# Strassen's seven products in the two binary layers of a transformer block, with the weight sums on VectorE

**Trace summary.** One profiled execution on the slowest core, in us unless ns is written; L12 is line 12 of the kernel. 1 busy time (PEld: TensorE's weight loads), 2 busy tenths in 40 slices (PEclk: granted clock), 3 DMA queues, 4 the chain that ended last, 5 costly groups with the idle time before them and its releaser, 6 DMA issues.

```text
span 1723.6 us, 19013 instructions; the slowest of 8 cores (1722.0 to 1723.6 us)
## 1 busy us (share of the span) xinstructions
PE 1658.4 (96%) x7824; PEld 748.4 (43%) x7824; DVE 456.3 (26%) x443; ACT 356.1 (21%) x381; POOL 326.9 (19%) x278
## 2 busy tenths in 40 slices
PE   4999999789899999999999999999999999999998
PEld 1444444334334444444444444444444444444443
DVE  3349999799740000000000111000000000000010
ACT  0247776566400000000000001330000000000000
POOL 3205556356100000000011114870000000001010
PEclk8999999899999999999999999999999999999999
DMA  9833244221351111111132343440111111123141
GB/s 199 139 104 49 38 68 65 34 37 32 114 180 37 37 37 37 37 37 39 47 91 68 120 136 80 68 61 25 37 45 41 37 37 37 37 61 110 61 144 40
DMA packets 48660, 116.67 MB, mean 68 GB/s; under 512 B 5312, under 2 KB 21824, under 8 KB 48448
## 3 DMA queue, kind: packets, MB, share of 16 engines
q1 hardware_dynamic: 22944, 75.60, 13.9%
q0 software_dynamic: 23328, 31.47, 11.9%
q10 hardware_dynamic: 2304, 8.39, 1.4%
HBM read 113.36 MB, written 16.78 MB: 76 GB/s over the span
## 4 chain that ended last, share of the span: by engine, by line
PE 76%; DVE 10%; issue 7%; DMA 3%; POOL 2%; ACT 1%; DVEq 0%; ACTq 0%; POOLq 0%; SPq 0%
PE ps L420 64%; PE ps L344 5%; DVE mem L659 4%; DVE bnd L654 2%; DMA wkp_sb<-w_kp 2%; PE ps L406 2%; PE ps L322 2%; POOL w L771 2%; DVE n L646 1%; PE ps L314 1%; PE ps L371 1%; DVE wo_sb L677 1%; DVE wo_raw L682 1%; DVE xntm L598 0%; PE ps L401 0%
## 5 line engine op out<-in xcount | busy, mean ns | idle before, releaser
L420 PE MATMUL ps<-h_sb,kr 128*128 128x512 f16 x5120 | 1108.1, 380 | 4.2 <-DVE kr L725 4.2
L420 PEld LDWEIGHTS ps<-h_sb,kr 128*128 128x128 fp8e4 x5120 | 501.3, 98 | 610.8 <-issue 8.2
L435 ACT ACTIVATE h_sb<-ps,tcols_sb 128x1024 f16<-128x1024 f32 x128 | 142.4, 1113 | 1041.5 <-PE ps L420 829.8
L725 DVE TENSOR_SCALAR kr<-kr 128x1024 int32<-128x1024 int32 x80 | 62.8, 791 | 1001.4 <-DMA kr<-k1t 798.8
L805 POOL TENSOR_TENSOR accb<-accb,xr 128x1024 f32<-128x1024 f32 x16 | 37.5, 2345 | 1059.9 <-DMA xr<-x_fm 1059.9
L344 PE MATMUL ps<-xn_sb,w 128*128 128x512 f16 x1024 | 230.6, 381 | 8.0 <-POOL w L771 5.7
L771 POOL TENSOR_TENSOR w<-k0r 128x1024 fp8e4<-128x1024 fp8e4 x64 | 150.1, 2348 | 102.4 <-DMA k0r<-k0b 60.0
L344 PEld LDWEIGHTS ps<-xn_sb,w 128*128 128x128 fp8e4 x1024 | 99.0, 98 | 135.0 <-issue 20.3
L371 PE MATMUL ps<-xn_sb,kq_sb 128*128 128x512 f16 x512 | 117.4, 384 | 1.8 <-ACT xn_sb L454 1.8
L798 POOL TENSOR_TENSOR ret_sb<-mem 128x512 bf16<-128x512 f32 x32 | 50.1, 1566 | 153.8 <-DVE mem L662 153.8
L371 PEld LDWEIGHTS ps<-xn_sb,kq_sb 128*128 128x128 bf16 x512 | 50.0, 99 | 61.3 <-issue 4.2
(11 more groups left out here) (78 smaller groups left out, 548.5 us busy)
## 6 DMA issues: line engine op xcount, KB each, us to landing
kr<-k1t SPq DMA_DIRECT2D x64, 512.0 KB, 3.7
xt<-x_tm SPq DMA_DIRECT2D x16, 512.0 KB, 11.5
k0r<-k0t POOLq DMA_DIRECT2D x64, 128.0 KB, 2.7
k0r<-k0b POOLq DMA_DIRECT2D x64, 128.0 KB, 2.8
acc_d<-ob SPq DMA_DIRECT2D x8, 1024.0 KB, 5.7
kr<-k2t SPq DMA_DIRECT2D x16, 512.0 KB, 5.3
accb<-acc_d SPq DMA_DIRECT2D x16, 512.0 KB, 5.8
xr<-x_fm SPq DMA_DIRECT2D x16, 512.0 KB, 7.0
```

The costliest lines, as they stand in the source:

```text
L420: mm = e.matmul(ps[:, half * 512:half * 512 + 512], lhsT=w[:, kc, :], rhs=h[:, kc, half * 512:half * 512 + 512], start=(kc == 0), stop=(kc ...
L435: e.activation(out, bank(key), AF.Relu, scale=scale).then_inc(drained[U[key][1]], 1)
L725: e.tensor_scalar(w, w, 7, PM1, op0=ALU.logical_shift_left, op1=ALU.bitwise_xor).then_inc(r_kr, 1)
```

**Starting point.**

- time, median of 3 runs: 1726.62 us (1725.67 to 1727.33)
- time of the profiled execution: 1725.14 us
- its span on the slowest core: 1723.6 us
- TensorE matmul, busy: 1658.4 us (96%)
- VectorE, busy: 456.3 us (26%)
- ScalarE, busy: 356.1 us (21%)
- GpSimd, busy: 326.9 us (19%)
- mean granted TensorE clock of the cores: 0.985 to 0.990

**Reference program.**

```python
xn = _layernorm(x)                                    # [1, 16384, 1024]
return x + attn(xn) + ffn(xn)                         # attn: phase memory over chunks of 64, D = 1024

def ffn(x, k0, k1, k2, s0, s1, s2):                   # FEATURES = (4096, 4096, 1024)
    def dense(kernel_bool, x):
        return x @ where(kernel_bool, 1.0, -1.0)
    h = s0 * dense(k0, concatenate([x, -x]))          # k0 [2048, 4096]
    h = relu(h) * 2
    h = s1 * dense(k1, h)                             # k1 [4096, 4096]
    h = relu(h) * 2
    return s2 * dense(k2, h)                          # k2 [4096, 1024]
```

**Change tried.** The second and third layer are computed in pairs. A pair joins output chunk j of the lower half of the features with chunk j of the upper half; the inputs are split in halves of 16 chunks and the 1024 tokens in halves of 512. A group has 16 pairs in layer two and 4 in layer three. A pair's eight products of 16 matmuls become seven, P1 to P7, in the Winograd form of Strassen's scheme, on four sums of weights and four sums of activations (T1 to T4). P1, P6, P7 and P4 run on in one PSUM bank, P5 and P3 in another; between two of them ScalarE copies the bank out, or VectorE adds it to a copy (`combine`). The four weight sums of a pair, fp8 of 2048 elements a partition each, are formed on VectorE (`weight_sums`), from bytes coded in one buffer of three quarters and one of one quarter (`code`). Activations of layer two go to DRAM and come back (`store_h2`, `reload_h2`), all but the first quarter and the last chunk; T1 to T4 (`sum_t1` to `sum_t4`) are formed on VectorE at the start of each layer. The residual x is added by an accumulating DMA in place of GpSimd. The order on VectorE is that of `period`.

```diff
+NP = 20
+BANK_OF = {"P1": 0, "P6": 0, "P7": 0, "P4": 0, "P2": 1, "P5": 2, "P3": 2}
+def is_l1(i):
+    return i % NP < 16
...
+def pe_order():
+    for gr in range(2):
+        i0 = NP * gr
+        yield "P1", i0
+        yield "P5", i0
+        for i in range(i0, i0 + NP - 1):
+            yield "P3", i
+            yield "P2", i
+            yield "P6", i
+            yield "P1", i + 1
+            yield "P7", i
+            yield "P5", i + 1
+            yield "P4", i
+        i = i0 + NP - 1
+        if gr == 0:
+            yield "P3", i
+            yield "P2", i
+            yield "P6", i
+            yield "l0", 0
+            yield "P7", i
+            yield "l0", 1
+            yield "P4", i
+            for n in range(2, 32):
+                yield "l0", n
+        else:
+            yield "P6", i
+            yield "P2", i
+            yield "P7", i
+            yield "P3", i
+            yield "P4", i
...
+    for what, i in pe_order():
+        if what == "l0":
+            b = 2 * ((3, 3)[i] if i < 2 else (i - 2) % 4)
+            use(("l0", 1, i), b, b + 1)
+        else:
+            use((what, i), BANK_OF[what] + 3 * (i % 2))
...
-        def layer(name, gr, m, h, below):
-            key = (name, gr, m)
-            n = kr_n[key]
-            e.wait_ge(r_kr, n + 1)
+        def product(nm, i):
+            gr, first, l1 = i // NP, i % NP in (0, 16), is_l1(i)
+            layer = 0 if l1 else 1
+            if nm in ("P1", "P2"):
+                e.wait_ge(r_code, 2 * i + 1)
+            elif nm == "P4":
+                e.wait_ge(r_code, 2 * i + 2)
+            elif nm in ("P5", "P6"):
+                e.wait_ge(r_s12, 2 * i + (1 if nm == "P5" else 2))
+            else:
+                e.wait_ge(r_s34, 2 * i + (1 if nm == "P7" else 2))
+            key = (nm, i)
             ps = take(e, key)
-            w = kr[n % NKR][:].bitcast(FP8)
-            for half in range(2):
-                for kc in range(32):
-                    if m == 0 and half == 0 and (kc == 0 or kc >= 28):
-                        emptied(e, (below, gr, max(kc, 27)))
-                    mm = e.matmul(ps[:, half * 512:half * 512 + 512], lhsT=w[:, kc, :],
-                                  rhs=h[:, kc, half * 512:half * 512 + 512], start=(kc == 0), stop=(kc == 31))
+            w = weights(nm, i).rearrange("p (k n) -> p k n", k=16)
+            for kc in range(16):
...
+                if first and nm in ("P5", "P6", "P7", "P4") and (gr, layer, kc) in sums_at:
+                    r = {"P5": r_t1, "P6": r_t2, "P7": r_t3, "P4": r_t4}[nm]
+                    e.wait_ge(r, sums_at[gr, layer, kc])
+                mm = e.matmul(ps, lhsT=w[:, kc, :], rhs=operand(nm, i, kc),
+                              start=(kc == 0 and nm in ("P1", "P2", "P5")),
+                              stop=(kc == 15), skip_group_check=True)
             mm.then_inc(filled[U[key][1]], 1)
...
+        for what, i in pe_order():
+            if what == "l0":
+                layer0(1, i)
+            else:
+                product(what, i)
...
+        def copy_out(nm, i):
+            key = (nm, i)
+            full(e, key)
+            e.activation(XT[{"P1": "X1", "P5": "X5", "P6": "X2"}[nm], i % 2][:], bank(key),
+                         AF.Identity).then_inc(drained[U[key][1]], 1)
...
-        def signs(n):
-            e.wait_ge(d_kr[n % NKR], 16 * (n // NKR + 1))
-            w = kr[n % NKR][:].bitcast(I32)
-            e.tensor_scalar(w, w, 7, PM1, op0=ALU.logical_shift_left, op1=ALU.bitwise_xor).then_inc(r_kr, 1)
+        def code(i):
+            g = parity(i)
+            e.wait_ge(d_wg[g], 16 * (sum(parity(j) == g for j in range(i)) + 1))
+            w = wg[g][:].rearrange("p a n -> p (a n)").bitcast(I32)
+            e.tensor_scalar(w, w, 7, PM1, op0=ALU.logical_shift_left, op1=ALU.bitwise_xor).then_inc(r_code, 1)
+            e.wait_ge(d_w22[i % 3], 16 * (i // 3 + 1))
+            w = w22[i % 3][:].bitcast(I32)
+            e.tensor_scalar(w, w, 7, PM1, op0=ALU.logical_shift_left, op1=ALU.bitwise_xor).then_inc(r_code, 1)
+        def weight_sums(i):
+            g, i_prev = parity(i), before(i)
+            e.wait_ge(r_code, 2 * i + 2)
+            if i_prev is not None:
+                full(e, ("P7", i_prev))
+            if i == NP + 1:
+                full(e, ("l0", 1, 31))
+            e.tensor_tensor(ws[g][:, 1, :], wg[g][:, 0, :], wg[g][:, 2, :], op=ALU.subtract,
+                            saturate=False).then_inc(r_s34, 1)
+            e.wait_ge(r_s34, 2 * i + 1)
+            e.tensor_tensor(wg[g][:, 2, :], wg[g][:, 2, :], w22[i % 3][:], op=ALU.add, saturate=False).then_inc(r_s12, 1)
+            if i_prev is not None:
+                full(e, ("P6", i_prev))
+            e.wait_ge(r_s12, 2 * i + 1)
+            e.tensor_tensor(ws[g][:, 0, :], wg[g][:, 2, :], wg[g][:, 0, :], op=ALU.subtract,
+                            saturate=False).then_inc(r_s12, 1)
+            if i_prev is not None:
+                full(e, ("P3", i_prev))
+            e.wait_ge(r_s12, 2 * i + 2)
+            e.tensor_tensor(ws[g][:, 2, :], wg[g][:, 1, :], ws[g][:, 0, :], op=ALU.subtract,
+                            saturate=False).then_inc(r_s34, 1)
...
+        def sum_t1(gr, layer, kc0, kc1):
...
+            b12 = h1[:, kc0:kc1, 512:1024]
+            e.tensor_tensor(b12, b12, b11, op=ALU.subtract).then_inc(r_t1, 1)
+        def sum_t2(gr, layer, kc0, kc1):
...
+            e.tensor_tensor(T2s[:, kc0:kc1, :], h1[:, 16 + kc0:16 + kc1, 512:1024], h1[:, kc0:kc1, 512:1024],
+                            op=ALU.subtract).then_inc(r_t2, 1)
+        def sum_t3(gr, layer, kc0, kc1):
...
+            e.tensor_tensor(T3s[:, kc0:kc1, :], T2s[:, kc0:kc1, :], b11, op=ALU.subtract).then_inc(r_t3, 1)
+        def sum_t4(gr, layer, kc0, kc1):
...
+            e.tensor_tensor(T4s[:, kc0:kc1, :], h1[:, 16 + kc0:16 + kc1, 0:512], T2s[:, kc0:kc1, :],
+                            op=ALU.subtract).then_inc(r_t4, 1)
+        def combine(nm, i):
+            key = (nm, i)
+            if is_l1(i):
+                x = XT[{"P2": "X1", "P3": "X2", "P7": "X5"}[nm], i % 2]
+                emptied(e, ({"P2": "P1", "P3": "P6", "P7": "P5"}[nm], i))
+                full(e, key)
+                e.tensor_tensor(x[:], bank(key), x[:], op=ALU.add).then_inc(drained[U[key][1]], 1)
+                return
...
+            full(e, key)
+            e.scalar_tensor_tensor(a, bank(key), tcol("fin"), a, op0=ALU.mult,
+                                   op1=ALU.add).then_inc(drained[U[key][1]], 1)
...
+            if n == 13:
+                code(0)
+            if n in (17, 19, 21, 23):
+                if n == 17:
+                    emptied(e, ("l0", 0, 31))
+                sum_t1(0, 0, *sum_batches(0, 0)[(n - 17) // 2])
+            if n == 24:
+                weight_sums(0)
+            if n in (25, 27, 29):
+                if n == 25:
+                    full(e, ("o", 1, 7))
+                sum_t2(0, 0, *sum_batches(0, 0)[(n - 25) // 2])
...
+        def period(i):
+            gr, j = i // NP, i % NP
+            l1 = is_l1(i)
+            if j == 0:
+                if gr == 0:
+                    for b in sum_batches(0, 0):
+                        sum_t3(0, 0, *b)
+                code(i + 1)
+            if j == 15:
+                for b in sum_batches(gr, 1)[:2]:
+                    sum_t1(gr, 1, *b)
+            if not l1:
+                combine("P3", i)
+            combine("P2", i)
+            if j == 16:
+                for b in sum_batches(gr, 1):
+                    sum_t3(gr, 1, *b)
+            if j == 0 and gr == 0:
+                full(e, ("o", 3, 7))
+                for b in sum_batches(0, 0):
+                    sum_t4(0, 0, *b)
+            weight_sums(i + 1)
+            combine("P3" if l1 else "P6", i)
+            if j == 15:
+                for b in sum_batches(gr, 1)[2:]:
+                    sum_t1(gr, 1, *b)
+                for b in sum_batches(gr, 1)[:2]:
+                    sum_t2(gr, 1, *b)
+            if not is_l1(i + 1):
+                combine("P1", i + 1)
+            if j == 16:
+                for b in sum_batches(gr, 1):
+                    sum_t4(gr, 1, *b)
+            if j < NP - 2 and j != 15:
+                code(i + 2)
+            combine("P7", i)
+            if j == 15:
+                for b in sum_batches(gr, 1)[2:]:
+                    sum_t2(gr, 1, *b)
+            if not is_l1(i + 1):
+                combine("P5", i + 1)
+            if j == 15:
+                code(i + 2)
+            if not l1:
+                combine("P4", i)
         for gr in range(2):
+            i0 = NP * gr
+            if gr:
+                code(i0)
+                weight_sums(i0)
+                for kc0, kc1 in sum_batches(1, 0):
+                    emptied(e, ("l0", 1, 2 * kc1 - 1))
+                    sum_t1(1, 0, kc0, kc1)
+                    sum_t2(1, 0, kc0, kc1)
+                    sum_t3(1, 0, kc0, kc1)
```

(290 more changed lines are left out.)

101 lines of the change are left out of this document (41 added, 60 removed).

**Forecast.** The prediction took TensorE as the bound in the layers that change: 138 us of matmuls saved, 50 us given back in waits and added VectorE work, -88 us in sum, so 1638 us, range 1605 to 1682.

**Outcome.** New time over old: 0.9603, so faster.

The kernel takes 1657.95 us after the change and 1726.95 us before it: the ratio is 0.9603, with a 95% interval of 0.9592 to 0.9614, so 69 us or 4.0% are gained, where 88 us were forecast. The span of the profiled execution fell from 1723.6 to 1655.8 us.

A forecast was written before the change was run, and what follows sets the result against it.

The forecast's parts named there:

- The saving, 138 us: Layers two and three: seven half-size products for eight take 640 matmuls of 215.8 ns, 138 us, off TensorE's path.
- The period of layer two just fits: Each pair: VectorE's 12.5 to 13.9 us of work fits the four products, 13.8 us, between P2's end and P4's start.
- The 5 us booked for waits in all periods: Pair periods: 5 us in all booked for waits, as VectorE's work just fits.
- the entries into layer three: At each entry T2 delays P7's combine by 3 us, T3 and T4 the next P4 by 9: 24 us, both groups.
- The output projection, 9 us forecast: Output projection, where VectorE is already busy: 9 us lost.
- The first period, 4 us forecast: First period of the changed layers: 4 us lost.
- The first layer of group two, 8 us forecast: There GpSimd sets a pace of 3.8 us a chunk; new VectorE sums beside it cost 8 us.
- The strongest way to slower: Four fp8 sums take 16.9 us at 2.06 ns an element, every P4 waits about 7; near 1900 us; slower 0.05.

**Why the direction and the saving were right, and the gain was 20 us short.**

**The cause of the measured outcome.** TensorE bounds the second and third layer, and seven products for eight take 640 of its 5120 matmuls away. Taken away alone, in the kernel before, they are worth 139 us (1588.0 us). The change gains 69 us of them. Nearly all of the other 70 are given back where a weight sum or a sum of activations stands in VectorE's queue ahead of an operation that TensorE waits for: with the weight sums cut to 64 columns the kernel took 1596.22 us, so the whole sums cost 61.7 us. The remaining 8 us no run separates. Of the 61.7 us, 23.1 came from one place in the queue: with the P6 combine of layer three moved between the second and third sum, and no work taken away, the kernel took 1634.85 us.

**The saving, 138 us: right.** It was taken from the step of one matmul in the chain, 215.8 ns, not from the mean of one, 380 ns, in which the overlap is counted twice. In the inner of layer two the chain after the change is TensorE alone.

**The period of layer two just fits: right, at the low end.** The forecast gave VectorE 12.5 to 13.9 us of work, from the P2 combine to the P7 combine, within 13.8 us of products. The upper end follows from 2.6 us a weight sum. The lower one needs 2.26 us, which no row of the kernel before shows; the sums then took 2.28 to 2.29 us. VectorE's timeline of the kernel after the change, one period of layer two, from the P2 combine to the P7 combine:

```profile
603.68 0.69 DVE L974 TENSOR_TENSOR X<-ps,X 128x512 f32<-128x512 f32 x1 [11.69 <-PE ps L538]
604.29 2.28 DVE L911 TENSOR_TENSOR ws<-wg 128x2048 fp8e4<-128x2048 fp8e4 x1
...
615.48 0.69 DVE L974 TENSOR_TENSOR X<-ps,X 128x512 f32<-128x512 f32 x1
```

The P7 combine ends at 616.17 us, 12.49 us after the start of the P2 combine, and TensorE's P4 starts 1.06 us later, at 617.23. The 5 us booked for waits in all periods were not needed. How near the edge it is was shown by a fifth sum of the same length in 28 of these periods: P4 then waited 1.19 us each time and the kernel took 1702.06 us. The utilization would not have told: VectorE is busy for 60% of the span and idle for 11.69 us ahead of that P2 combine. The window from P6's start, behind P2, to P4's start (us, busy time and instructions of each engine, granted clock, DMA share, GB/s) tells it:

```profile
core 3: us, PE busy (x) PEld busy (x) DVE busy (x) ACT busy (x) POOL busy (x), PEclk, DMA share, GB/s
603.41:617.23 13.82, 13.82 (x66) 6.23 (x64) 12.17 (x9) 3.36 (x5) 0.00 (x0) 1.00 0.26 76
```

VectorE is busy for 12.17 of these 13.82 us.

**The step that failed: the entries into layer three, 24 us forecast, about 50 measured.** The forecast carried the order of layer two into layer three. It had T2 delay P7's combine by 3 us once a group; the trace shows a wait of 2.84 us, with the last parts of T1 ahead of that combine too. It had T3 and T4 delay a P4 by 9, once a group. A wait of 8.9 us is there, but ahead of P7 and for the P6 combine; its size agrees by chance. In layer two ScalarE empties P6's bank; in layer three VectorE does, behind all four sums, so each of the three layer-three periods with sums waits, not only the first: 34.3 us in six waits. Behind such a wait TensorE is also slower, which the forecast left out: 16 matmuls took 5.2 to 5.3 us for 3.62, some 10 us in the six. With the 5.7 us of the two waits for T2 that makes 50 us.

**The output projection, 9 us forecast: 10.4 measured.** VectorE had some 20 us of new work (T1, T2, four sums and a coding) in a stage in which it had been busy for 63.6 of 80.5 us; the four sums of the first pair, in one block, held back an output by 8.8 us. **The first period, 4 us forecast: about 6 measured.** TensorE waited 3.57 us at P4, whose matmuls then took 1.68 us more, and 0.84 us at P3. The 32 matmuls at its start took 2.85 us more at a low clock, but about 2.9 us of a slow start were there before the change too.

**The first layer of group two, 8 us forecast: none.** Its time stayed within 0.1 us. The new VectorE sums did collide with GpSimd's, but the collision fell mostly on VectorE, which had time there: GpSimd's median in that layer was 2026 ns before and 2024 after, and only a few of its instructions took 2.3 to 2.8 us. Two chunks of the layer now run among the last products of group one, which gives GpSimd a start; what the collision would have cost without it no run shows.

**Luck in the number.** For the 9, the 4 and the 8 us just named the forecast gave no rows. The entries came out 26 us dearer than forecast, while 13 us booked for the periods and for the first layer of group two came to nothing. So the miss of 20 us is smaller than that of the step that failed.

**The strongest way to slower did not come about.** It had the four sums take 16.9 us, at 2.06 ns an element, the mean of an operation that ran mostly beside GpSimd: its 1024 elements took 2.10 us in the median, and 1.28 us at 128.59 us in the kernel before, where GpSimd computed nothing. Beside an idle GpSimd, as in the window above, the fp8 sum takes 1.12 ns an element (2.29 us for 2048). Beside a busy one about that rate was real: three of these sums, in the first layer of group two, took 3.91 to 4.23 us. The Trainium skill, "VectorE: DVE Perf Modes", section "Side-by-side: where the cycles go for N=2048 bf16", gives 2293 ns for 2048 elements at one element a cycle and 1224 ns at two; the traces agree, with 2.28 to 2.29 us for 2048 fp8 elements and 1.22 us for 2048 f16 elements.

**What to carry to other kernels.**

When work is moved to an engine with room, don't compare its share of the span; list its queue from the moment when its input is ready to the moment when the bound engine needs the result, once for every variant of the period, and look who empties each buffer there. An emptying that another engine waits for should stand ahead of work that is not due yet: moved forward by two sums, one combine gave 23 us of 1658 for no work at all. To know what a change can be worth, take its saving alone in the kernel before; here that split 69 us into 139 gained and 70 given back.

**What the runs showed of the hardware.**

A wait of a few us can cost TensorE more than its length. Windows of the kernel after the change (us, busy time of each engine and instructions, granted clock, DMA share, GB/s): the wait ahead of P7, the two parts of P7, and the products behind it:

```profile
core 3: us, PE busy (x) PEld busy (x) DVE busy (x) ACT busy (x) POOL busy (x), PEclk, DMA share, GB/s
...
962.90:967.00 4.10, 0.00 (x0) 0.00 (x1) 4.00 (x4) 0.00 (x0) 0.00 (x0) 1.00 0.56 111
967.00:969.50 2.50, 2.47 (x8) 0.98 (x9) 1.75 (x3) 0.00 (x0) 0.00 (x0) 0.62 0.60 210
969.50:972.10 2.60, 2.60 (x10) 1.05 (x9) 0.00 (x0) 0.00 (x0) 0.00 (x0) 0.71 0.01 3
972.20:985.90 13.70, 13.70 (x65) 6.24 (x64) 3.01 (x4) 0.00 (x0) 0.85 (x1) 1.00 0.51 124
```

The granted clock fell to 0.62 and 0.71 of full speed in the mean of the two parts, so part of P7 ran at 1.2 GHz, the lower of the clock's two levels, and was 1.00 again in the next products; the 4.15 us wait cost 5.83. The Trainium skill, "TensorE: Matmul & The Clock Gate", section "What's actually happening", calls the half rate the default that activity releases; the rows agree.

Behind waits of 1.19 us, in the kernel with the fifth sum, 16 matmuls took 3.61 us, as without a wait. Behind waits of nearly 3 us both came out: behind the wait of 2.84 us for T2 it was 3.61 us in the kernel after the change, and 5.08 and 5.12 us in that with the fifth sum. Behind 2.80 us, with the short weight sums, it was 5.30 us, and behind 2.98 us, with the combine moved, 5.15. So the length of a wait alone does not tell here what it costs.

A VectorE sum beside a GpSimd instruction takes nearly the time of both. Timeline of the kernel after the change in the first layer of group two, f16 sums of 1024 elements on VectorE while GpSimd forms the weights of that layer:

```profile
1083.95 2.73 DVE L937 TENSOR_TENSOR h_sb<-h_sb 128x1024 f16<-128x1024 f16 x1 [7.70 <-ACT h_sb L551]
...
1084.11 2.02 POOL L1096 TENSOR_TENSOR w<-k0r 128x1024 fp8e4<-128x1024 fp8e4 x1
...
1086.79 0.69 DVE L947 TENSOR_TENSOR t_sb<-h_sb 128x1024 f16<-128x1024 f16 x1
```

A sum of this form takes 0.69 us between two GpSimd instructions and 2.73 us beside one of 2.02 us, nearly the sum of both (2.71 us), and GpSimd keeps its median. Another pair of the same layer:

```profile
1057.93 3.00 DVE L947 TENSOR_TENSOR t_sb<-h_sb 128x1024 f16<-128x1024 f16 x1
1058.34 2.03 POOL L1096 TENSOR_TENSOR w<-k0r 128x1024 fp8e4<-128x1024 fp8e4 x1
```

The two VectorE sums begin 0.16 and 0.41 us before the GpSimd instruction, and both end 0.55 to 0.56 us after it, as if blocked until it was done. The Trainium skill, "SBUF — State Buffer", section "Who interferes with whom", has a VectorE instruction with two SBUF inputs contend with a GpSimd instruction that reads SBUF, and calls the shared ports an exclusive lock; these rows agree. It also has the order of issue decide who blocks; here VectorE's records begin first, and yet VectorE's are the long ones. TensorE's time in that layer stayed within 0.1 us: VectorE had time there, 7.70 us of it ahead of the first of these sums.
